# Cross attention of narrow heads: the weighing behind the first half of the weights' turns

## The edit

In the cross attention, TensorE's weighing of batch `step - 2` is issued after the first half of the turns of batch `step - 1`, no longer ahead of it. The self attention's order is as before. The other engines' programs are as before.

```diff
             if cross and step % G == 3 and g < GROUPS:
                 project_k(g)
-            if cross and 2 <= step < BATCH + 2:
-                weigh(step - 2)
             if 1 <= step <= BATCH:
                 flip_p(step - 1, 0)
             if not cross and step % G == 3 and g < GROUPS:
                 project_k(g)
-            if not cross and 2 <= step < BATCH + 2:
+            if 2 <= step < BATCH + 2:
                 weigh(step - 2)
             if step % G == 3 and g < GROUPS:
                 project_q(g)
```

## What the kernel has to compute

```python
q = x1 @ Wq.T + bq
k = x2 @ Wk.T + bk
v = x2 @ Wv.T + bv
...
scores = jnp.einsum('bhnd,bhmd->bhnm', q, k) * scale
attn = jax.nn.softmax(scores, axis=-1)
o = jnp.einsum('bhnm,bhmd->bhnd', attn, v)
o = o.transpose(0, 2, 1, 3).reshape(b, n, DIM)
return o @ Wo.T + bo
```

## The kernel as it stood

| what | value |
| --- | --- |
| time, median of 3 runs | 1484.99 us (1484.2 to 1485.06) |
| the profiled execution's own time | 1484.47 us |
| its span | 1482.6 us |
| its mean granted TensorE clock | 0.978 |
| busy over the span: TensorE, VectorE, ScalarE, GpSimd | 93%, 62%, 54%, 44% |
| from 365 to 390 us: TensorE, VectorE, ScalarE | 24.25, 19.05, 18.61 us of 25 |
| from 465 to 490 us: TensorE, VectorE, ScalarE | 24.07, 22.85, 20.49 us of 25 |
| granted clock from 365 to 390 and from 465 to 490 us | 1.00, 1.00 |
| one weighing, from its first to its last matmul (from 500.86 us) | 1.08 and 1.06 us |
| half a batch's turns (from 502.89 us) | 1.10 us |

### One profiled run, no edit

One profiled execution on the slowest core, in us unless ns is written; L12 is line 12 of the kernel. 1 busy time (PEld: TensorE's weight loads), 2 busy tenths in 40 slices (PEclk: granted clock), 3 DMA queues, 4 the chain that ended last, 5 costly groups with the idle time before them and its releaser, 6 DMA issues.

```text
span 1482.6 us, 38210 instructions
## 1 busy us (share of the span) xinstructions
PE 1380.7 (93%) x14581; PEld 1052.2 (71%) x14581; DVE 915.2 (62%) x2370; ACT 796.8 (54%) x1526; POOL 655.6 (44%) x680
## 2 busy tenths in 40 slices
PE   6999999996999989999699998899999999998997
PEld 5666666664777777887466666678888888885864
DVE  3344444435889975434679999785677767765223
ACT  4544545444788864545267775655545455542521
POOL 3344445434225642006687875542234444443034
PEclk9999999998999999999889999999999999999999
DMA  5020330000475812237000000000000000001323
GB/s 162 20 66 26 85 117 8 13 1 6 154 291 201 292 62 79 80 124 272 20 12 3 2 2 2 2 14 6 6 2 11 12 12 8 9 11 45 110 61 91
DMA packets 97820, 92.60 MB, mean 62 GB/s; under 512 B 21869, under 2 KB 71658, under 8 KB 97386
## 3 DMA queue, kind: packets, MB, share of 16 engines
q1 hardware_dynamic: 93034, 80.71, 16.8%
q0 software_dynamic: 4608, 9.45, 2.0%
HBM read 31.92 MB, written 58.21 MB: 61 GB/s over the span
## 4 chain that ended last, share of the span: by engine, by line
PE 71%; POOL 8%; DVE 8%; issue 6%; ACT 5%; SPq 2%; DMA 1%; DVEq 0%; POOLq 0%; ACTq 0%
PE bank L3208 6%; PE bank L3243 5%; PE bank L3222 4%; PE bank L1615 4%; PE bank L3196 4%; PE bank L1631 4%; PE bank L947 4%; POOL s_p L1294 4%; PE bank L874 4%; PE bank L880 3%; PE bank L903 3%; PE bank L924 3%; PE bank L3234 3%; PE bank L2582 2%; PE bank L891 2%
## 5 line engine op out<-in xcount | busy, mean ns | idle before, releaser
L1401 ACT COPY s_pT<-bank 77x512 f32<-77x512 f32 (+1 forms) x256 | 135.0, 584 | 72.7 <-PE bank L1615 72.6
L2980 POOL TENSOR_TENSOR s_p<-s_p,s_inverse 128x616 f32<-128x616 f32 x64 | 76.9, 1221 | 204.5 <-DVE s_inverse L3123 204.5
L1615 PE MATMUL bank<-ident,s_p 128*77 128x128 f32 (+1 forms) x1024 | 142.5, 287 | 16.8 <-ACT s_p L1392 10.1
L1615 PEld LDWEIGHTS bank<-ident,s_p 128*77 128x77 f32 (+1 forms) x1024 | 117.9, 150 | 45.7 <-ACT s_p L1392 28.7
L1294 POOL TENSOR_TENSOR s_p<-s_p,s_peak 128x1024 f32<-128x1024 f32 x64 | 120.2, 1899 | 33.6 <-DVE s_peak L1485 33.6
L1392 ACT ACTIVATE s_p<-s_p 128x616 f32<-128x616 f32 (+1 forms) x128 | 111.2, 889 | 30.9 <-POOL s_p L1294 27.0
L3107 DVE TENSOR_REDUCE s_peak<-bank 128x8 f32<-128x616 f32 x64 | 50.7, 793 | 96.4 <-PE bank L3222 96.4
L753 DVE TENSOR_TENSOR s_aT<-bank,s_weight 128x512 f32<-128x512 f32 (+1 forms) x64 | 44.1, 690 | 96.9 <-PE bank L924 58.1
L3208 PE MATMUL bank<-pos_bias,s_ctx 128*32 128x128 f32 x3072 | 90.5, 274 | 1.7 <-ACT s_kT L3018 1.7
L3038 ACT ACTIVATE s_p<-s_p 128x616 f32<-128x616 f32 x64 | 46.9, 732 | 83.7 <-DVE s_p L3111 83.7
L1471 DVE TENSOR_TENSOR s_p<-bank,pos_bias 128x1024 f32<-128x1024 f32 x64 | 77.6, 1217 | 21.8 <-PE bank L1604 21.8
(11 more groups left out here) (365 smaller groups left out, 3378.8 us busy)
## 6 DMA issues: line engine op xcount, KB each, us to landing
sorted_tokens<-s_zero SPq DMA_DIRECT2D x4, 5632.0 KB, 19.4
sorted_tokens<-s_zero SPq DMA_DIRECT2D x8, 2560.0 KB, 16.3
routed_tokens<-s_routed SPq DMA_DIRECT2D x24, 256.0 KB, 2.3
s_tokens<-sorted_tokens SPq DMA_DIRECT2D x48, 64.0 KB, 1.8
s_rows<-sorted_tokens SPq DMA_DIRECT2D x48, 64.0 KB, 1.8
x_all<-x SPq DMA_DIRECT2D x8, 256.0 KB, 3.2
w_s_gateup<-s_gateup SPq DMA_DIRECT2D x1, 2048.0 KB
out<-x_all SPq DMA_DIRECT2D x8, 256.0 KB, 2.9
```

What stands on the lines that cost most here:

```text
L1401: nc.scalar.copy(pT[0:keys, b % 2, 4 * q:4 * q + 4, :].rearrange("m h t -> m (h t)"), bank[0:keys, flip_bank("p", b, q), :]).then_inc(drai ...
L1615: last = nc.tensor.transpose(bank[0:keys, into, j * T:(j + 1) * T], p[:, b % 2, 4 * q + j, :], core.ident[:, :])
L2980: nc.gpsimd.tensor_tensor(part, part, inverse[:, b % 2, heads].unsqueeze(2).to_broadcast([P, HU, M]), ALU.mult).then_inc(share_ready, 1)
```

## On the chip

Run time went up by 3.6%.

| what | before | after |
| --- | --- | --- |
| median time | 1485.55 us (1482.97 to 1488.89) | 1539.33 us (1533.97 to 1546.58) |
| ratio, with its 95% interval | | 1.0359 (1.0337 to 1.0381): slower by 3.6% |
| the profiled execution's span | 1482.6 us | 1533.9 us |
| its mean granted TensorE clock | 0.978 | 0.963 |
| TensorE busy from 365 us to near the loop's end | 172.41 us of 180 (to 545 us) | 205.12 us of 235 (to 600 us) |

The loss arises in the loop of the cross attention: the last update of x in it starts at 555.68 us before and at 609.38 us after, 53.7 us later. The first update that the timeline shows stands at 365.75 and 369.58 us. Right behind the loop about 3 us come back, since the kernel before is at half clock there: its first eight matmuls of line 2582 take 6.61 us, and the same ones take 3.68 us after.

What follows compares the result with a forecast made beforehand. TensorE was taken to bound the cross attention. Waits of 4.7 us per four steps gave 23 us for 20 steps, plus 3 us for 12 lighter ones: 26 us in all, of which a little may come back; 1508 us, range 1494 to 1522.

Steps and rivals of the forecast that it cites:

- TensorE is the bound of the loop: Cross attention, 465 to 490 us: TensorE busy 24.07 us of 25, against ScalarE 20.49 and VectorE 22.85.
- the first half's exponential would be late: Four cross attention steps: ready about 1.0, 1.0, 0.5 and 1.9 us after TensorE reaches the turns; 4.4 us of waits.
- the weighing's own input would always be there: Weighing behind the first half's turns: its input has long been there, so no wait was forecast for it.
- The sum of the waits, 26 us: Cross attention loop: 23 us for 20 steps with the next stage's routing mixed in, 3 us for 12 lighter ones.
- The term for the lighter steps at the start: The 12 lighter cross attention steps: about 1 us per four steps, 3 us in all.
- every gap that opens on TensorE there is paid almost in full: Cross attention: TensorE, busy 24.07 of 25 us, passes nearly all of each wait on to the kernel's time.
- The way in which the kernel might have become faster: Cross attention: first half's copies run under the weighing, ScalarE gains over a microsecond a step, waits vanish, 1482 us; faster 0.04.

## Looking back

### Why the prediction was wrong

The main cause of the outcome is that TensorE now stands idle for ScalarE's exponential in most steps of the loop (25 waits), and that this idle time, beside its own 28 to 30 us, makes the granted clock of the loop fall to half speed in places, which costs another 19 to 26 us. The kernel went from 1485.55 to 1539.33 us, 53.8 us more, where 1508 us (1494 to 1522) were forecast.

- That TensorE is the bound of the loop, and that a gap in it is paid in full, held. The trace shows 28.1 us of waits for the exponential in 25 places, none over 2.1 us, and the loop, and with it the kernel, became longer by more than that.
- That the first half's exponential would be late, by 1.0, 1.0, 0.5 and 1.9 us in four steps, held within 0.2 us: 1.07, 1.16, 0.61 and 1.72 us. It was read rightly why ScalarE doesn't come earlier: in the trace its exponential stands behind the last copies, the smaller copies and a norm of 1.64 us. That the weighing's own input would always be there did not quite hold: behind the turns it waited 1.1 us in three places.
- The sum of the waits, 26 us, was about right. In the changed kernel's trace 28.1 us of new waits stand against 4.6 us of an older one that is gone, and its slow stretches hide some. With the waits filled by otherwise useless work, so that the clock stayed at full speed, the kernel took 1513.24 us (transposes) and 1515.52 us (matmuls), 28 and 30 us more than the kernel before in the same measurements. The term for the lighter steps at the start, 1 us for four steps, was too small: there one wait of 1.97 us and one of 0.52 us stand in four steps.
- The step that failed is "every gap that opens on TensorE there is paid almost in full", taken as the whole price. The granted clock of 1.00 in the loop was treated as given. With the gaps the loop has 0.88 in the mean from 365 to 600 us. Once slow, the turns of half a batch take 1.99 us for 1.10 us. The kernels with the gaps filled have 22 to 23 us of extra work in the place of waits, and are still 19 to 26 us faster than the changed kernel (1534.96 and 1539.33 us in two measurements). That is the missing term, and idle time is shown as its cause, since matmuls and transposes in the gaps both take it away. The Trainium skill describes such a case in TensorE: Matmul & The Clock Gate, "A second HAM failure mode: psum-queue depth-cycling": small idle times between groups of matmuls, frequent enough, make the clock swing between half and full. This trace agrees, with no idle time for the exponential over 2.1 us and several falls in one loop.
- The way in which the kernel might have become faster, ScalarE getting ahead because the first half's copies run under the weighing, did not come about: those copies do run under it, but ScalarE then waits for the second half's turns (2.28 us in one step) and its norms still come after them.

For the greater part it is not the order of the matmuls in itself. With the old order and only a wait for the same exponential put ahead of the weighing, the kernel took 1526.79 us, 41.6 us of the loss. And with ScalarE's norms moved out of the way of the exponential, the changed order takes 1504.27 us, 31 to 35 us less than with the norms late. That move is no gain in itself: in the old order it costs 17 us (1502.15 us), with 8.8 us of waits for the last copies. What stays open is the 8 to 12 us between the changed order and the wait alone; a part goes with a lower clock, and 4 to 7 us at equal clock have no cause shown, so the order may have a share in them.

### What to carry to other kernels

Before an engine at its bound is given work that waits, look at what it did in the time in which the input was made: here 2 us of weighing covered an exponential that came 0.5 to 1.9 us after the turns could have begun. On TensorE, price new gaps twice: once as time, and once as clock for all that comes behind them; here the second term was nearly as large as the first. Filling the gaps with throwaway work is a cheap way to tell the two terms apart.

### What the runs showed of the hardware

- Waits of at most 2.1 us, one in nearly every step, sufficed to make the granted clock fall from full speed (2.4 GHz) to half (1.2 GHz), several times in the loop. In the changed kernel half speed begins behind six of the eight waits of 1.49 us or more (363.05, 390.50, 417.94, 472.67, 541.06 and 575.37 us) and behind none of the 17 shorter ones, of at most 1.33 us. The kernel before kept full speed from 365 to 545 us. So did the changed one with its gaps filled, apart from one short fall near the start with matmuls as filling (to 367 us, behind a wait of 2.09 us that had no filling).
- A slow part doesn't end with the gap that stands at its start: from 472.67 to about 492 us all of TensorE's work took nearly double its time, although it was busy without a break.
- Transposes of f32 in the gaps held the clock just as matmuls did (1.00 from 365 to 580 us). The Trainium skill, in TensorE: Matmul & The Clock Gate, "Part 4: PE-mode transpose", has transposes not count as busy for the clock in the same way. Here the measurement decides, and for these transposes it shows no such difference.
- A kernel's mean granted clock varies between its runs (0.957 to 0.969 with the change), and its time with it (1546.58 to 1533.97 us): the spread of the changed kernel, 12.6 us, is wider than that of the kernel before, 5.9 us.
